# A transformer block on one core: nine units in the body of the attention loops, and bias tables written from DRAM to DRAM

### What does this kernel compute?

```python
x = x + 0.5 * ffn(layernorm(x))
# attention, 16 heads of 16, T = 1024
att = einsum('bhqd,bhkd->bhqk', q, k) / sqrt(D)
att = att + rel_emb[buckets].transpose(2, 0, 1)[None]   # depends on q - k and the head alone
att = softmax(where(causal, att, -inf))
x = x + (att @ v).reshape(B, T, C) @ W_proj.T + b_proj
x = x + 0.5 * ffn(layernorm(x))
```

### Which lines change?

The body of the loops of the attention core holds nine units, so that each engine goes round its loop three times and not nine times. The tables have a row pitch of 512 elements in DRAM. They are written by two DMAs that read `relrow` and write 128 shifted rows of 384 elements for each head, without SBUF, matmuls or copies; their landing is waited for at the start of the attention core, no longer at the end of the constants. The key-major strip is loaded in two DMAs per head and unit where it was one. The small loads are issued ahead of the weights, and weights have a semaphore for each array.

```diff
+PITCH = 4 * P
@@ Core
+        self.tables = ctx.enter_context(nc.semaphore("tables"))
@@ prepare
         @block.sync
         def _(sp):
+            with nc.allow_non_contiguous_dma("small transposed loads"):
+                sp.dma_start(embT[:, :], d["L0_attn_rel_emb"].rearrange("b h -> h b")).then_inc(s_emb, 16)
+                sp.dma_start(core.ffn_qk_b[:, :], ...).then_inc(s_rows, 16)
+                sp.dma_start(core.attn_qk_b[:, :], ...).then_inc(s_rows, 16)
             for k, (name, at, n) in enumerate((("L0_ffn_in_proj_w", 0, 6), ("L0_ffn_out_proj_w", 6, 2),
                                                ("L0_attn_W_attn", 8, 6), ("L0_attn_W_proj", 14, 2))):
-                sp.dma_start(wraw[:, at:at + n, :], ...).then_inc(s_w, 16)
-            with nc.allow_non_contiguous_dma("small transposed loads"):
...
+                sp.dma_start(wraw[:, at:at + n, :], ...).then_inc(s_w[k], 16)
             sp.dma_start(b1raw[:, :], ...).then_inc(s_b1, 16)
             sp.wait_ge(s_linesb, 2)
             sp.dma_start(relrow, line[:, :, :]).then_inc(s_line, 16)
             sp.wait_ge(s_line, 16)
-            for way in range(2):
-                for at in range(0, AH, AH // 4):
-                    src = bass.AP(tensor=relrow.tensor, offset=(at * 2 + way) * 3 * P,
-                                  ap=[[1, P], [2 * 3 * P, AH // 4], [1, 2 * P]])
-                    sp.dma_start(hankel[:, way * AH + at:way * AH + at + AH // 4, :], src).then_inc(s_near[way], 16)
-            sp.wait_ge(s_teven, AH // 4)
-            sp.wait_ge(s_todd, AH // 4)
-            sp.dma_start(neard.rearrange("h p k -> p h k"), toeplitz[:, 0:AH, :]).then_inc(s_neard, 16)
...
-            sp.wait_ge(s_neard, 48)
+            for way, dst in enumerate((neard, neardT)):
+                src = bass.AP(tensor=relrow.tensor, offset=way * 3 * P, ap=[[2 * 3 * P, AH], [0, P], [1, 3 * P]])
+                sp.dma_start(bass.AP(tensor=dst.tensor, offset=1, ap=[[P * PITCH, AH], [PITCH + 1, P], [1, 3 * P]]),
+                             src).then_inc(core.tables, 16)
+            sp.wait_ge(s_rows, 16 * 11)
@@ prepare, tensor (the copies of ACT and DVE out of PSUM go in the same way)
-            for j in range(AH):
...
-                nc.tensor.matmul(core.ps[:, i % 4, :], flip[:, :], hankel[:, h:h + 2, :], start=True,
-                                 stop=True).then_inc(s_tps, 1)
@@ triples
-    with eng.Fori(lo // 3, (count - hi) // 3) as it:
-        for u in range(3):
-            body(it * 3 + u, u)
+    with eng.Fori(0, (count - hi - lo) // 9) as it:
+        for u in range(9):
+            body(it * 9 + (lo + u), (lo + u) % 3)
@@ attention_core, sync
                 for hh in range(HG):
-                    sp.dma_start(biasT[:, u, hh, :],
-                                 neardT[bass.ds(n % NHG * HG + hh, 1), :, :].rearrange("h p k -> p (h k)")
-                                 ).then_inc(s_bT[u], 16)
+                    for at, w in ((0, 2 * P), (2 * P, P)):
+                        sp.dma_start(biasT[:, u, hh, at:at + w],
+                                     neardT[bass.ds(n % NHG * HG + hh, 1), :, P:P + w].rearrange("h p k -> p (h k)")
+                                     ).then_inc(s_bT[u], 16)
...
+            sp.wait_ge(core.tables, 32)
             load(0, 0)
@@ macaron
-    neard = scratch("neard", (AH, P, 2 * P))
-    neardT = scratch("neardT", (AH, P, 3 * P))
+    neard = scratch("neard", (AH, P, PITCH))
+    neardT = scratch("neardT", (AH, P, PITCH))
```

More of the change, by code:

```diff
@@ L156, in prepare @@
         wraw = ph.sb("wraw", [P, 16, C])
-        hankel = ph.sb("hankel", [P, 2 * AH, 2 * P])
-        toeplitz = hankel
         b1raw = ph.sb("b1raw", [NE * FB, P])
-        s_near = [ph.sem("near0"), ph.sem("near1")]
-        s_b1, s_b1ps, s_b1sb, s_teven, s_todd = (ph.sem(x) for x in ("b1", "b1ps", "b1sb", "teven", "todd"))
-        flip = ph.sb("flip", [P, P])
+        s_b1, s_b1ps, s_b1sb = (ph.sem(x) for x in ("b1", "b1ps", "b1sb"))
         embT = ph.sb("embT", [AH, NBUCKET])
@@ L169, in prepare @@
         colf = ph.sb("colf", [P, P])
-        s_w, s_emb, s_rows, s_line, s_neard, s_flip = (
-            ph.sem(x) for x in ("w", "emb", "rows", "line", "neard", "flip"))
+        s_w = [ph.sem(f"w{k}") for k in range(4)]
+        s_emb, s_rows, s_line = (ph.sem(x) for x in ("emb", "rows", "line"))
         s_pool, s_dve, s_ident, s_tps, s_tsb, s_linesb = (
@@ L187, in _ @@
         def _(sp):
+            with nc.allow_non_contiguous_dma("small transposed loads"):
+                sp.dma_start(embT[:, :], d["L0_attn_rel_emb"].rearrange("b h -> h b")).then_inc(s_emb, 16)
+                sp.dma_start(core.ffn_qk_b[:, :], d["L0_ffn_in_proj_b"][0:2 * C].rearrange("(j p) -> p j", p=P)).then_inc(s_rows, 16)
+                sp.dma_start(core.attn_qk_b[:, :], d["L0_attn_b_attn"][0:2 * C].rearrange("(j p) -> p j", p=P)).then_inc(s_rows, 16)
             for k, (name, at, n) in enumerate((("L0_ffn_in_proj_w", 0, 6), ("L0_ffn_out_proj_w", 6, 2),
                                                ("L0_attn_W_attn", 8, 6), ("L0_attn_W_proj", 14, 2))):
-                sp.dma_start(wraw[:, at:at + n, :], d[name].rearrange("(m p) c -> p m c", p=P)).then_inc(s_w, 16)
-            with nc.allow_non_contiguous_dma("small transposed loads"):
-                sp.dma_start(embT[:, :], d["L0_attn_rel_emb"].rearrange("b h -> h b")).then_inc(s_emb, 16)
-                sp.dma_start(core.ffn_qk_b[:, :], d["L0_ffn_in_proj_b"][0:2 * C].rearrange("(j p) -> p j", p=P)).then_inc(s_emb, 16)
-                sp.dma_start(core.attn_qk_b[:, :], d["L0_attn_b_attn"][0:2 * C].rearrange("(j p) -> p j", p=P)).then_inc(s_emb, 16)
+                sp.dma_start(wraw[:, at:at + n, :], d[name].rearrange("(m p) c -> p m c", p=P)).then_inc(s_w[k], 16)
             sp.dma_start(b1raw[:, :], d["L0_ffn_b1"].rearrange("e (k p) -> (e k) p", p=P)).then_inc(s_b1, 16)
@@ L199, in _ @@
             sp.wait_ge(s_line, 16)
-            for way in range(2):
-                for at in range(0, AH, AH // 4):
-                    src = bass.AP(tensor=relrow.tensor, offset=(at * 2 + way) * 3 * P,
-                                  ap=[[1, P], [2 * 3 * P, AH // 4], [1, 2 * P]])
-                    sp.dma_start(hankel[:, way * AH + at:way * AH + at + AH // 4, :], src).then_inc(s_near[way], 16)
-            sp.wait_ge(s_teven, AH // 4)
-            sp.wait_ge(s_todd, AH // 4)
-            sp.dma_start(neard.rearrange("h p k -> p h k"), toeplitz[:, 0:AH, :]).then_inc(s_neard, 16)
[L208 to L212, removed]
-            sp.wait_ge(s_neard, 48)
-            sp.wait_ge(s_rows, 16 * 9)
+            for way, dst in enumerate((neard, neardT)):
[3 more added lines that the diff above has]
+            sp.wait_ge(s_rows, 16 * 11)
         @block.gpsimd
@@ L225, in _ @@
             nc.gpsimd.iota(col[:, :], pattern=[[1, P]], base=P, channel_multiplier=-1).then_inc(s_ident, 1)
[L227 to L230, removed]
             nc.gpsimd.memset(core.mhalf[:, :], -0.5).then_inc(s_pool, 1)
@@ L242, in _ @@
             link(nc.vector.memset(zero[:, :], 0.0))
-            dve.wait_ge(s_emb, 48)
+            dve.wait_ge(s_emb, 16)
             link(nc.vector.tensor_scalar(rel[:, :], embT[:, :], -1.0, embT[:, NBUCKET - 1:NBUCKET], ALU.mult, ALU.add))
@@ L267, in _ @@
                 link(nc.vector.tensor_scalar(core.mask[:, h * P:(h + 1) * P], colf[:, :], 1.0, -BIG, ALU.min, ALU.mult))
-            dve.wait_ge(s_rows, 16 * 9)
+            dve.wait_ge(s_rows, 16 * 11)
             link(nc.vector.tensor_scalar(core.rows["ln2_g"][:, :], core.rows["ln2_g"][:, :], 0.5, None, ALU.mult))
@@ L272, in _ @@
             nc.vector.tensor_copy(core.b1T[:, :], core.ps[:, 7, 0:NE * FB]).then_inc(s_b1sb, 1)
[L273 to L277, removed]
         @block.scalar
@@ L290, in _ @@
                                core.ps[:, i % 4, 0:KB * P].rearrange("p (k c) -> p k c", k=KB)).then_inc(s_tsb, 1)
[L291 to L295, removed]
         @block.tensor
@@ L299, in _ @@
             pe.wait_ge(s_ident, 1)
-            pe.wait_ge(s_w, 64)
             for i, (slot, _, _) in enumerate(jobs):
+                if slot in (0, 6, 8, 14):
+                    pe.wait_ge(s_w[(0, 6, 8, 14).index(slot)], 16)
                 if i >= 4:
@@ L309, in _ @@
             nc.tensor.transpose(core.ps[:, 7, 0:NE * FB], b1raw[:, :], core.ident[0:NE * FB, 0:NE * FB]).then_inc(s_b1ps, 1)
-            pe.wait_ge(s_tsb, len(jobs))
-            pe.wait_ge(s_flip, 1)
-            for j in range(AH):
[L313 to L317, removed]
-                nc.tensor.matmul(core.ps[:, i % 4, :], flip[:, :], hankel[:, h:h + 2, :], start=True,
-                                 stop=True).then_inc(s_tps, 1)
 def ffn_attention(core, name, x, rows, logits, first):
@@ L1831, in near @@
                         sp.wait_ge(s_low, STEPS * (n - 1) + STEPS // 2 + (hh + 1) * HALF)
```

(4 more changed lines are left out.)

### What did one profiled run look like?

How to read it: one execution, slowest core, us unless ns; L and a number is a source line. 1 busy time by engine, 2 the same in 40 slices (tenths; PEclk the granted TensorE clock), 3 DMA queues, 4 the chain that set the end, 5 groups by cost and what they waited for, 6 DMA issues and landing times. The chain is left out here.

```text
span 2953.2 us, 56968 instructions
## 1 busy us (share of the span) xinstructions
PE 2395.0 (81%) x15893; PEld 1437.2 (49%) x15896; DVE 2160.7 (73%) x5661; ACT 1676.0 (57%) x4003; POOL 820.7 (28%) x855
## 2 busy tenths in 40 slices
PE   3899999567739959999999999999878999983263
PEld 2566666456525524444444444444465666663242
DVE  3688888634958868888888888888456888886066
ACT  1454454314724419988988889889504544442154
POOL 0243443153534430000000000000113434430745
PEclk7899999779969969999999999999999999996677
DMA  6111110474225554435434544443151211101721
GB/s 191 46 58 50 64 64 29 157 245 138 73 89 171 170 131 100 102 84 104 97 84 93 107 86 95 101 88 84 51 192 51 65 43 64 64 29 57 205 67 70
DMA packets 232570, 284.92 MB, mean 96 GB/s; under 512 B 39904, under 2 KB 200736, under 8 KB 231664
## 3 DMA queue, kind: packets, MB, share of 16 engines
q1 hardware_dynamic: 206048, 221.95, 28.1%
q0 software_dynamic: 16384, 50.35, 5.3%
q10 hardware_dynamic: 9872, 9.45, 1.0%
HBM read 188.53 MB, written 93.11 MB: 95 GB/s over the span
## 5 line engine op out<-in xcount | busy, mean ns | idle before, releaser
L2181 DVE CUSTOM_DVE_ANT_0 banks<-banks,attn_bias 128x128 f32<-128x128 f32 (+7 forms) x1024 | 763.4, 777 | 158.7 <-PE banks L1890 121.3
L2094 ACT ACTIVATE attn_probT<-banks 128x512 f32<-128x512 f32 x1152 | 626.2, 605 | 92.8 <-PE banks L1907 75.9
L1890 PE MATMUL banks<-attn_kst,attn_qst 96*128 96x512 bf16 (+3 forms) x1536 | 435.1, 343 | 66.0 <-DVE attn_low L2181 26.2
L1907 PE MATMUL banks<-attn_qst,attn_kst 99*128 99x256 bf16 (+3 forms) x2176 | 405.8, 287 | 4.4 <-ACT attn_probT L2094 1.4
L1929 PE MATMUL banks<-attn_probT,attn_vb 128*32 128x256 f32 (+3 forms) x4352 | 321.1, 405 | 1.3 <-ACT attn_probT L2094 1.1
L1890 PEld LDWEIGHTS banks<-attn_kst,attn_qst 96*128 96x128 bf16 x1536 | 115.8, 99 | 346.1 <-DVE attn_low L2181 224.4
L2239 POOL CAST attn_lowp<-attn_lowT 128x32 bf16<-128x32 f32 x64 | 13.5, 211 | 903.1 <-DVE attn_lowT L2189 903.1
L451 PE MATMUL banks<-ffn_a_xT,winT 128*128 128x512 f32 x512 | 250.5, 612 | 6.7 <-ACT ffn_a_kT L652 2.9
L1907 PEld LDWEIGHTS banks<-attn_qst,attn_kst 99*128 99x128 bf16 x2176 | 191.7, 99 | 130.1 <-ACT attn_probT L2094 39.2
L2082 ACT COPY banks<-attn_biasT 128x512 f32<-128x512 f32 x384 | 222.1, 604 | 41.6 <-DMA attn_biasT<-neardT 23.0
L622 ACT ACTIVATE ffn_a_prob<-banks,ffn_a_negm 128x128 f32<-128x128 f32 x512 | 182.9, 380 | 13.1 <-DVE ffn_a_negm L760 11.6
(11 more groups left out here) (260 smaller groups left out, 4499.3 us busy)
## 6 DMA issues: line engine op xcount, KB each, us to landing
attn_qst<-qparts SPq DMA_DIRECT2D x384, 64.0 KB, 2.7
attn_kst<-kparts SPq DMA_DIRECT2D x192, 128.0 KB, 4.6
attn_biasT<-neardT SPq DMA_DIRECT2D x128, 192.0 KB, 5.1
rows<-ffn_a_xb SPq DMA_DIRECT2D x32, 512.0 KB, 2.9
rows<-ffn_a_y SPq DMA_DIRECT2D x32, 512.0 KB, 3.1
ffn_t_xs<-in_L_ffn_w_dram SPq DMA_DIRECT2D x16, 1024.0 KB, 10.1
attn_bias<-neard SPq DMA_DIRECT2D x128, 128.0 KB, 2.1
qparts<-qkv_part SPq DMA_DIRECT2D x32, 384.0 KB, 2.8
```

The source lines that it names most:

```text
L1890: mm = nc.tensor.matmul(score[k % 2][:, a:e], qst[0:K6, u, half, hh, ii * P:(ii + 1) * P], kst[0:K6, u, hh, a:e], start=True, stop=True)
L1907: mm = nc.tensor.matmul(tbank[t % 3][:, at:at + nb * P], kst[:, u, hh, j * P:(j + 1) * P], qst[:, u, half, hh, x:x + nb * P], start=(k == ...
L2094: nc.scalar.activation(probT[:, g % 2, i, 0:w], tbank[t % 3][:, 0:w], ACT.Exp, scale=-1.0).then_inc(s_exp, 1)
L2181: nc.vector.tensor_tensor_reduce(out=part, in0=part, in1=bias[:, hh, T - w:T], scale=1.0, scalar=BIG, op0=ALU.add, op1=ALU.min, accum_out= ...
```

### What were the times without the change?

| | before |
|---|---|
| median of 3 runs | 2949.98 us |
| the profiled execution's own time | 2954.9 us |
| span of the profile | 2953.2 us |
| busy TensorE / VectorE / ScalarE / GpSimd | 2395.0 / 2160.7 / 1676.0 / 820.7 us |
| DMA | 284.92 MB, 232570 packets |

### Faster or slower?

Change in run time: -1.6%.

The kernel after takes 2907.71 us (median of 8 runs, 2898.69 to 2910.75) against 2951.48 us before (median of 8 runs beside it, 2947.14 to 2956.3). The ratio is 0.9844, with a 95% interval of 0.9829 to 0.9859. It is faster by about 44 us by the medians and 46 us by the ratio. The experiments have their own runs of the kernel before beside them (median of 11 runs 2950.54 us, 2942.96 to 2952.56); gains by the ratio and by the medians differ by up to some us, and where they matter both are given.

What follows compares the result with a forecast made beforehand. Both changed places were taken to lie on the path, as every phase ends in a barrier, with engines nearly always busy inside attention units. Sum: 2950 - 30 (loops) - 20 (constants) + 1 (additional issues), about 2900 us, between 2880 and 2925.

Steps and rivals of the forecast that it cites:

- six fewer jumps of the hardware loop: Attention core: units 30.3 us apart inside the body, 35.2 us across the loop's end; six jumps go, saving 30 us.
- The longer body costs nothing: Attention core: units written out straight already run at 30.3 us, so a longer body should cost nothing.
- The constants: Before the first feed-forward: phase ends at about 24 us, its load queues behind 6.3 MB, landing 10 to 30 us sooner; 20 taken.
- the time of the table writes: SyncE's queue after the constants: 6.3 MB of tables take 18 us at about 350 GB/s, 36 us at half that rate.
- The additional loads: Attention core: 128 additional bias strip issues on SyncE, two units ahead, cost 1 to 2 us at the start alone.
- The other side: Tables: shifted DRAM-to-DRAM rows at a tenth of the rate, first load waits 180 us, about 3060 us; chance of slower 0.04.

### Why was the prediction right?

The forecast was 2900 us, between 2880 and 2925, and the kernel takes 2907.7 us.

**The main cause: six fewer jumps of the hardware loop.** The step was: units stand 30.3 us apart inside a body and 35.2 us across the loop's end, so a jump costs 5 us, and six fewer save 30 us. It held. With the longer loop body alone the kernel took 2913.84 us, 34.5 us less than before by the ratio (0.9883, 0.9869 to 0.9898), and the attention core had two distances of 34 to 35 us left where there were eight. What happens at a jump is in the trace: TensorE stands for about 3 us and waits for no other engine, and then runs at a granted clock of 0.50 (1.2 GHz) for about 5 us. The forecast had the whole distance and so the slow clock too, without naming it; why TensorE stands was not isolated. The size was a little low: with the loop body alone the core became 34.9 us shorter, 5.8 us for each jump and not 5. The forecast took 30.3 us for an undisturbed unit, but in a body of three every distance that is not a jump lies beside one: beside a jump the distances are 30.3 to 30.7 us, and in the middle of the longer body 30.02 us.

**The longer body costs nothing.** It held for the reason given: units that were written out already ran at 30.3 us, and in the middle of a body of nine they run at 30.0 us.

**The constants: the right mechanism, at the small end.** The step was: the phase ends at about 24 us and not at 66, but the next load stands behind 6.3 MB of tables in SyncE's queue, so that 10 to 30 us are gained, with 20 as the likeliest. The load was issued at 22.65 us, and the first group started at 56.14 us where it had started at 69.57: 13.4 us. With the new constants, tables and split loads alone the kernel took 2936.55 us, 12.4 us less than before by the ratio (0.9958, 0.9945 to 0.9971). The term that was mis-sized is the time of the table writes: 18 us at the reload's rate or 36 at half of it, and it was 38 us (6.29 MB at 166 GB/s). The shift of the rows seems to have a part in it: in one run without it the second table landed after 28.4 us, not 37.2. That the load stands in one queue with the tables is the larger reason that 43 us of an earlier issue gave 13: with the table writes on ScalarE's queue, and nothing else changed, the first load was there 13.8 us after its issue and not 33.5, the first group started at 40.73 us, and the kernel took 2891.41 us. A part of that wait is SyncE's own: issuing the loads of the first two groups took it 17.42 us behind the tables, and 0.82 us with the tables on the other queue.

**The additional loads: 1 us.** The issues of bias strips rose by 128. The first two units of the core are 1.3 us longer in the whole change than with the longer loop body alone (32.44 + 31.22 against 31.79 + 30.59 us), as forecast. The whole core is 3.7 us longer (947.44 against 943.75), which was not forecast; with bodies of three units the same loads cost nothing over the whole core (978.62 against 978.68). Of the 2.4 us behind the first two units 1.1 lie at the first jump (35.06 against 33.95 us); whether any of them come from the split loads was not taken apart.

**The other side.** Table writes at a tenth of the rate would have made it 3060 us; they ran at about half.

That the sum came out within 8 us is in part luck: the loops gave 34.5 us where 30 were forecast, the constants with the tables and split loads 12.4 where 19 were (20 for the earlier load, less 1 for the additional issues), and the two misses partly cancel. The two parts of the change multiply to the measured whole (0.9883 x 0.9958 = 0.9842 against 0.9844, where the intervals leave room for some 7 us).

### What carries over to other kernels?

Where all engines are nearly busy inside a hardware loop, measure the distance of equal work inside the body and across the jump; their difference times the number of jumps that go is a first estimate of what a longer body can give (here 30 us, of 34.5 measured), and it holds the slower clock after the pause as well as the pause. A transfer that nobody awaits yet is not free: look at what comes behind it in the same queue, and try to give bulk writes a queue of their own when the next phase's first load is short. Test such a change in its parts: here the two ratios multiply to the whole, so that nothing larger than the noise of some 7 us was hidden between them.

### What had not been expected

Two DMAs from DRAM to DRAM, 6.29 MB together, ran at 166 GB/s, and in one run with rows that begin at multiples of 2048 bytes at 216 GB/s, where a load of 4 MB into SBUF ran at about 350 GB/s in the same phase of the kernel before. Moving such a write from one queue to another made it slower itself (45.3 against 37.2 us for the second table) and the kernel 16.3 us faster by the medians. Issuing the first two loads of 0.5 MB each took SyncE 17.42 us behind the tables in its queue, and 0.82 us with the tables in the other. A jump of the loop also lengthens the distances beside it, to 30.3 to 30.7 us from the 30.02 us in the middle of a longer body; why was not taken apart.
